# GpSimd's scaling of x's second layout put at another place in the order of an attention and mixture-of-experts kernel

**Trace summary.** The page is one execution under the profiler, slowest core; times in us unless marked ns, Lnnn a source line. Parts: engine busy times, 40 slices in busy tenths (PEclk is TensorE's granted clock), DMA queues, the critical chain, the costliest instruction groups (busy, mean ns, idle before and its releaser), DMA issues.

```text
span 1240.6 us, 29993 instructions
## 1 busy us (share of the span) xinstructions
PE 1183.9 (95%) x10878; PEld 961.6 (78%) x10879; DVE 687.1 (55%) x1800; ACT 504.8 (41%) x806; POOL 468.3 (38%) x371
## 2 busy tenths in 40 slices
PE   7999999999999999899999999999999999999997
PEld 6666666666666666688888888888888888888997
DVE  3688989899989999944462222222222222222332
ACT  3355555555555555555422222222222222222452
POOL 3322444444444444316455423222222222222322
PEclk9999999999999999999999999999999999999999
DMA  6554655665566554425444433333333333333432
GB/s 177 131 151 139 183 167 173 179 168 175 177 176 179 164 142 130 107 47 105 77 78 80 75 52 51 51 51 51 51 51 51 51 51 51 51 51 43 53 53 35
DMA packets 180752, 125.01 MB, mean 101 GB/s; under 512 B 106241, under 2 KB 161793, under 8 KB 180641
## 3 DMA queue, kind: packets, MB, share of 16 engines
q1 hardware_dynamic: 153152, 85.37, 28.4%
q0 software_dynamic: 26400, 37.09, 17.6%
q10 hardware_dynamic: 1088, 1.05, 0.2%
HBM read 61.18 MB, written 45.49 MB: 86 GB/s over the span
## 4 chain that ended last, share of the span: by engine, by line
PE 57%; DVE 1%; DMA 1%; issue 0%; POOL 0%; ACT 0%; SPq 0%; POOLq 0%; DVEq 0%
PE banks L602 57%; DMA out<-x_sb,token 1%; DVE row_max L1121 1%; PE banks L635 0%; DMA heads<-qT 0%; DVE att_rows L1134 0%; PE banks L660 0%; DVE q_less L1128 0%; PE banks L641 0%; POOL out L549 0%; PE banks L649 0%; DVE attn L1142 0%; ACT qT L950 0%; DVE xnT L1351 0%; DVE inv_sum L1139 0%
## 5 line engine op out<-in xcount | busy, mean ns | idle before, releaser
L549 POOL DMA_INDIRECT out<-x_sb,token x135 | 210.6, 1560 | 415.1 <-DVE x_sb L1477 348.0
L1471 DVE TENSOR_TENSOR heads<-qT,banks 128x1024 f32<-128x1024 f32 (+1 forms) x75 | 83.6, 1114 | 340.4 <-PE banks L602 340.4
L968 ACT ACTIVATE qT<-banks 128x1024 f32<-128x1024 f32 (+1 forms) x75 | 70.4, 939 | 462.8 <-PE banks L602 462.8
L602 PE MATMUL banks<-down_sb,heads 128*128 x1080 | 245.5, 379 | 0.9 <-DVE heads L1471 0.9
L602 PE MATMUL banks<-xnT,kT 128*128 128x256 f32 (+1 forms) x1216 | 242.8, 357 | 0.6 <-DVE xnT L1351 0.6
L602 PE MATMUL banks<-xnT,probs 128*128 128x256 f32 (+1 forms) x1184 | 238.5, 359 | 0.0
L602 PEld LDWEIGHTS banks<-xnT,kT 128*128 128x128 f32 x1216 | 212.1, 190 | 25.9 <-issue 0.7
L602 PEld LDWEIGHTS banks<-xnT,probs 128*128 128x128 f32 x1184 | 208.4, 190 | 25.1
L602 PEld LDWEIGHTS banks<-down_sb,heads 128*128 128x128 f32 x1080 | 204.0, 190 | 28.2 <-issue 1.1
L496 POOL DMA_INDIRECT sorted_x<-xn,slots_now x128 | 125.5, 981 | 219.1 <-PE banks L660 71.8
L1121 DVE TENSOR_REDUCE row_max<-banks 128x16 f32<-128x2048 f32 x64 | 146.5, 2289 | 24.2 <-PE banks L635 22.6
(11 more groups left out here) (191 smaller groups left out, 1220.5 us busy)
## 6 DMA issues: line engine op xcount, KB each, us to landing
xn<-sorted_x SPq DMA_DIRECT2D x240, 64.0 KB
x_sb<-in_x SPq DMA_DIRECT2D x16, 512.0 KB, 4.3
ctxT_sb<-in_ctx SPq DMA_DIRECT2D x16, 512.0 KB, 4.4
heads<-kT SPq DMA_DIRECT2D x128, 64.0 KB
heads<-qT SPq DMA_DIRECT2D x128, 64.0 KB
xT_sb<-in_xT SPq DMA_DIRECT2D x16, 512.0 KB
out<-x SPq DMA_DIRECT2D x16, 512.0 KB
gate_sb<-_L_ffn_kernel_gating_EDF SPq DMA_DIRECT2D x8, 512.0 KB
```

Of the source, the lines that this page charges most:

```text
L549: pool.indirect_dma_start(out=out[:, :], out_offset=bass.IndirectOffsetOnAxis(ap=token[:, v, h:h + 1], axis=0), in_=ys[:, 2 * u + h, :], i ...
L602: last = nc.tensor.matmul(dst, lhsT, rhs, start=(i == 0), stop=(i == len(pairs) - 1))
L968: nc.scalar.activation(gatedT[:, 0:w * F], all_banks[:, 1024 * place:1024 * place + w * F], ACT.Silu).then_inc(s_silu, 1)
L1471: nc.vector.tensor_tensor(fusedT[:, u, 0:w * F], gatedT[:, 0:w * F], gate_up[:, 1024:1024 + w * F], ALU.mult).then_inc(s_fuse, 1)
```

**Starting point.**

| what | before |
|---|---|
| median of 3 runs | 1244.8 us (1242.32 to 1244.85) |
| the profiled execution's own time | 1242.65 us |
| its span | 1240.6 us, granted clock 0.997 |
| PE busy | 1183.9 us (95%) |
| DVE busy | 687.1 us (55%) |
| ACT busy | 504.8 us (41%) |
| POOL busy | 468.3 us (38%) |
| L1121, row maxima, 64 of them | 146.5 us, 2289 ns each |
| L496, indirect row writes, 128 of them | 125.5 us, 981 ns each |
| load of x, 512 KB, issue to landing | 4.3 us |

**Reference program.**

```
# x, ctx: (64, 128, 256) f32: 64 sequences of 128 tokens
x = x + xattn(layernorm(x), ctx, ctx)        # 16 heads of 16
#   Q = layernorm(x) @ Wq + bq;  K = ctx @ Wk + bk;  V = ctx @ Wv + bv
#   softmax(Q K^T / 4) V @ Wo + bo
x = x + ffn(layernorm(x))                    # 8 experts, top 2 per token
#   router softmax, top_k 2, softmax of the two weights
#   out = sum over the two experts of  w * (silu(x @ Gate_e) * (x @ Up_e)) @ Down_e
```

**Patch.**

`scale_xT(g + 1)` is moved from behind the row writes and `root2` of step b = 1 to the head of that step, and gets one more wait: for the scores of the group's second sequence (`s_score` at 4(g+1) - 2, with the function's g being g+1). Nothing is added or removed in the arithmetic, and the layout of the stored factors stays.

```diff
@@ def scale_xT(g):
                 pool.wait_ge(s_piece, g * 4)
                 pool.wait_ge(s_xT, (g + 1) * 16)
                 pool.wait_ge(s_rstd_rep, g * 16)
+                pool.wait_ge(s_score, g * 4 - 2)
                 nc.gpsimd.tensor_tensor(xnT[:].rearrange("p c (b t) -> p c b t", t=TOK), xT_sb[:].rearrange("p c (b t) -> p c b t", t=TOK),
                                         rstd_rep.rearrange("p (t b) -> p b t", b=GROUP).unsqueeze(1).broadcast_to([P, DC, GROUP, TOK]),
                                         ALU.mult).then_inc(s_scaled, 1)
@@ def stage_a(g, u, core, prev, prev2, prev3, nxt, far):
                 for b in range(GROUP):
                     i = g * GROUP + b
+                    if b == 1 and nxt:
+                        scale_xT(g + 1)
                     if b == 2 and nxt:
                         keep_x(g + 1, 1 - u)
                     if g >= 3:
...
                     if b == 1 and prev:
                         root2(g - 1)
-                    if b == 1 and nxt:
-                        scale_xT(g + 1)
                     if b == 3 and far:
                         root(g + 2)
```

**Predicted.** The prediction took TensorE, waiting for VectorE's late row maxima in stage A, as the bound. About 1.1 us saved per group over fifteen groups gave 15 to 17 us, 14 counted: 1231 us, range 1220 to 1250.

**After the run.** Change in run time: +1.3%.

| what | before | after |
|---|---|---|
| median | 1241.99 us (10 runs, 1239.03 to 1244.94) | 1258.41 us (10 runs, 1253.56 to 1264.44) |
| ratio to before | | 1.0131, interval 1.0105 to 1.0157 |
| the profiled execution: span, granted clock | 1240.6 us, 0.997 | 1251.7 us, 0.991 |
| PE busy | 1183.9 us | 1190.7 us |
| DVE busy | 687.1 us | 668.0 us |

The kernel became 16.4 us slower. VectorE is busy 19.1 us less: the holds behind the scaling became shorter. TensorE is busy 6.8 us more with the same 10878 matmuls, and stands idle 61.0 us (1251.7 - 1190.7) where it stood 56.7 us.

The account below looks back on a forecast made before the run.

Parts of the forecast that it names:

- What bounds the kernel there: Stage A, about the first 530 us: TensorE, the longest engine, idles for VectorE's late row maxima, 27.5 us in 27 waits.
- What the scaling does to VectorE: GpSimd's 2.87 us scaling holds VectorE's 128x32 operation to 2.93 us; moved beside PSUM-reading row maxima, 2.9 us leave the third sequence.
- The start of the scaling: On GpSimd: near 351.0, after x's layout requested at 345.55, VectorE's last routing operation (350.31), and beside row maxima (350.54).
- The root behind the writes: On GpSimd after scaling and three writes: root ends near 358.8 instead of 355.8, and the third row maxima wait for it.
- a margin of 1.35 us: Third row maxima start near 359.1 instead of 360.46, 1.35 us earlier; TensorE saves about 1.1 us per group on average.
- The strongest way to a slower kernel: x lands before 350.3, second-sequence routing operations are held 2.5 us, each group loses 0.4 to 1.5 us; slower had chance 0.19.

**Why the prediction was wrong.**

The prediction was 1231 us, a gain; measured were 1258.41 us against 1241.99, a loss.

**The main cause.** The scaling now stands ahead of three row writes and the second layernorm's root on GpSimd, whose work goes in order. It waits for a load that lands 6.6 us (median) after its request, the writes follow (1.3 us each with their gaps), and VectorE may not begin the third sequence's row maxima until the root, which stands last, is done. VectorE waited 21.7 us for it in 12 groups, where it had not waited at all, and the third row maxima began 10.1 us behind the second ones (mean of these groups) instead of 9.7 before the change. With the root alone moved ahead of the writes, the kernel took 1223.44 us, against 1243.06 for the kernel before the change measured beside it.

**What bounds the kernel there**: that TensorE stands still because VectorE brings the row maxima late was right. With the root moved, TensorE's wait for them fell from 33.7 to 12.3 us and the time by 35.0 us, of which part is the clock, told below.

**What the scaling does to VectorE**: that VectorE's 128x32 operation, which took 2.93 us, was held by GpSimd's scaling of 2.87 us was right. After the change the same operation took 0.148 us in the median, and VectorE's busy time fell by 19.1 us. The row maxima, which read PSUM, were not held, as forecast (2.29 us beside the scaling too). Not foreseen was that the hold moved on to VectorE's 128x4 operation of the second sequence (0.125 us before, 1.46 us in the median after). In one group read closely it cost nothing of its own, since VectorE afterwards still waited 1.84 us for the root.

**The start of the scaling, the step that failed.** The prediction let the scaling start 5.45 us after the request for x's second layout: 4.3 us as for another load of the same size, and a little for the factors ahead of it. With a request 4.99 us ahead of the second row maxima, as in the one group that it read, that is 0.46 us behind their start. Measured, as the mean of twelve groups of the changed kernel, the request stood 4.4 us ahead of them and the scaling started 6.7 us after it, so 2.3 us behind their start (0.96 to 3.13): 1.9 us later than forecast, 1.3 of it from the time of the load and 0.6 from the time of the request. This load takes 6.6 us in the median, with 256 KB of factors asked for right ahead of it; in ten of the twelve groups 512 KB of weights are asked for right behind it, and in the two without them it took 5.2 and 5.3 us. "DMA: Bandwidth & Descriptors" of the Trainium skill, in "Issuing engines are not separate DMA queues", says that all transfers run on the same 16 engines and interleave; 4.3 against 6.6 us for 512 KB each fits that. With this load asked for one sequence earlier it landed in 4.4 us and the kernel took 1231.46 us, close to what was forecast, though TensorE then waited 8.6 us for the context's layout, which was not forecast.

**The root behind the writes**: the prediction had this term, with the right durations (2.87, three times 1.26, 1.04 us). It put the root's end 8.3 us behind the start of the second row maxima; it came 10.0 us behind it in the mean, late by nearly as much as the scaling's start. So the third row maxima, forecast at 8.56 us behind the second, came at 10.1. Before the change they stood at 9.92 us in the group that the prediction read, a margin of 1.35 us; in five of the twelve groups they stood at 9.3 us, as there the scaling held another of VectorE's routing operations for 2.4 us, as in this row of the kernel before:

```profile
228.82 2.35 DVE L1198 TENSOR_TENSOR tied<-rest,second 128x32 f32<-128x32 f32 x1
```

The mean was 9.7 us and the true margin 1.1 us, so that 1.5 us of delay (10.1 - 8.56) turned the sign. The margin hung on a duration that no row gave for this load, and the range should have shown it.

**The clock, a term left out.** The prediction counted waits only. Behind six gaps of 2.1 to 3.1 us TensorE's granted clock fell to half for about 4 us each, against one such fall before the change. With idle matmuls put into the changed kernel's gap it took 1250.58 us: 7.8 of the 16.4 us came back. "TensorE: Matmul & The Clock Gate" of the Trainium skill, in "Part 1: The HAM clock gate", says that the clock falls to 1.2 GHz when the array has been idle and comes back with activity; the trace agrees, with 0.50 granted from 203 to 206 us behind a gap of 2.85 us.

**The strongest way to a slower kernel** was given as 1257 us, 1.4 us from what was measured, but by the opposite event: x landing too early and holding VectorE's routing operations. In the changed kernel the last of them never took over 0.2 us in any group. The near number is an accident.

**What to carry to other kernels.**

Before an operation is moved forward in the program of an engine that works in order, look at what it waits for and at everything that it now stands in front of: a late input delays all of them, and the one that another engine needs soonest decides. Take the time to landing of the very load in question, at the place where it is issued; here a load of the same size took two thirds of it elsewhere (4.3 against 6.6 us). Read the margin over several groups and not from one. Price TensorE's gaps twice, as time and as the clock that may fall behind them (here about half of the loss).

**What the runs showed of the hardware.**

- A VectorE operation on 128x4 numbers that normally takes 0.125 us took up to 2.05 us in the changed kernel beside GpSimd's product of two SBUF tiles, and ended just behind it (228.31 + 1.75 = 230.06; the product ended at 230.03). Small reductions (0.17 to 0.19 us), a reciprocal (0.17 us), and operations that read PSUM (row maxima, 2.29 us) ran beside the same product at their usual time. "SBUF — State Buffer" of the Trainium skill, in "SBUF: two separate sides", says that GpSimd and a VectorE operation with two SBUF inputs or in a 2-port mode exclude each other for the whole instruction. The trace agrees for the 128x32 operation with two inputs that took 2.93 us, and this `tensor_scalar` with one SBUF input was held as well.
- TensorE's clock fell behind gaps of 3.07, 2.85, 2.71, 2.70, 2.27 and 2.12 us, and did not behind gaps of 2.30, 2.28 and 2.06 us of the same kernel. Before the change one of five gaps of 2.29 to 2.32 us was followed by a fall. The gap alone does not tell which one is followed by a fall.
- A 512 KB load landed in 4.3 us with 512 KB of weights asked for right behind it, and in 6.6 us with 256 KB of factors asked for right ahead of it besides. Of two loads of 512 KB asked for 0.6 us apart, the first landed in 4.4 us and the second in 5.9 us.
